# Last three chunks of a recurrent layer: second product over four banks with the next transposes inside it, small normalisation steps moved, last tiles apart

### What is the reference?

```python
# x: (8, 2048, 256); all matrices 256 x 256, w1 (1024, 256), w2 (256, 1024)
r = sigmoid(x @ Wr.T); k = x @ Wk.T; v = x @ Wv.T
scale = exp(t * log(sigmoid(decay)))              # t: position in the sequence
state = cumsum(k * v / clip(scale, 1e-10), axis=1) * scale
y = rmsnorm(r * state, ln_w) @ Wo.T
x1 = layernorm(x + y)                             # first normalisation
h = gelu(x1 @ (alpha1 * sign(w1)).T + b1)         # alpha: mean |w| of each row
out = layernorm(x1 + h @ (alpha2 * sign(w2)).T + b2)   # second normalisation
```

### Which lines change?

In the step of chunk 30, F2 takes all four tiles of a hidden block together, each into a bank of its own (`F2_four`), with the transposes of chunk 31 in two pairs within it; high and low halves of chunk 31's rows are made in two pairs of tiles (`x1h_halves`, `x1l_halves`). VectorE takes the low halves of chunk 31's rows before the statistics of chunk 29 (`zstats`), and it takes two small steps of chunk 31's first normalisation from GpSimd (`root_u_last`). In the step of chunk 29, F1 of one block instead of two stands before `sum_bounds`, ScalarE makes `yh` one GELU earlier, and GpSimd takes `y_scale` before `ysqs`. For chunk 31 the end of the second normalisation is done by tiles: GpSimd adds tile 0 (`z_first`), and tiles 2 and 3 each have their own moments and root.

```diff
--- before.py
+++ after.py
@@ -210,6 +210,7 @@
         s_xsq, s_xroot = sem("xsq_s"), sem("xroot_s")
         s_zst, s_zmv, s_zve, s_zrstd, s_zout = sem("zst_s"), sem("zmv_s"), sem("zve_s"), sem("zrstd_s"), sem("zout_s")
         s_zlast = sem("zlast_s")
+        s_zfirst, s_zve_tile, s_x1h_half = sem("zfirst_s"), sem("zve_tile_s"), sem("x1h_half_s")
         s_uneg, s_ushift = sem("uneg_s"), sem("ushift_s")
         s_zneg, s_zshift = sem("zneg_s"), sem("zshift_s")
         s_stored = [sem(f"stored_s{n}") for n in range(CPB)]
@@ -398,10 +399,10 @@
                 high(3)
                 low(3).then_inc(s_o, 1)
 
-            def T1(c, j, first):
+            def T1(c, j, first, tts=range(TT)):
                 if not first:
                     pe.wait_ge(s_gelu, HC * c)
-                for tt in range(TT):
+                for tt in tts:
                     pe.wait_ge(s_x1, TT * c + tt + 1)
                     last = transposes(ps_f[:, :, :], res[j], c, (tt,))
                 last.then_inc(s_t1, 1)
@@ -465,10 +466,7 @@
             def F2(c, left, pieces):
 
                 if 0 in pieces[0][0] and pieces[0][1].start == 0:
-                    if left > 2:
-                        pe.wait_ge(s_u, TT * c + 2 * TT)
-                    else:
-                        pe.wait_ge(s_zmul, 2 * c)
+                    pe.wait_ge(s_u, TT * c + 2 * TT)
                 for tiles, hcs in pieces:
                     for hc in hcs:
                         if tiles[0] == 0:
@@ -480,6 +478,29 @@
                                                         stop=(hc == HC - 1 and n == 1))
                     if tiles[-1] % 2:
                         last.then_inc(s_f2, 1)
+
+            def F2_four(c, j):
+
+                pe.wait_ge(s_zmul, 2 * c)
+                pe.wait_ge(s_u, TT * c + 2 * TT)
+
+                def products(tts, hc):
+                    pe.wait_ge(s_hl, HC * c + hc + 1)
+                    for tt in tts:
+                        for n, hh in enumerate((hid_hi, hid_lo)):
+                            last = nc.tensor.matmul(z_bank[tt], hh[:, hc, tt * P:(tt + 1) * P], w2T[:, :, hc, :],
+                                                    start=(hc == 0 and n == 0), stop=(hc == HC - 1 and n == 1))
+                    return last
+
+                for hc in range(HC - 3):
+                    products(range(TT), hc)
+                T1(c + 1, (j + 1) % CPB, False, (0, 1))
+                products(range(TT), HC - 3)
+                T1(c + 1, (j + 1) % CPB, False, (2, 3))
+                products((0, 1), HC - 2)
+                products((0, 1), HC - 1).then_inc(s_f2, 1)
+                products((2, 3), HC - 2)
+                products((2, 3), HC - 1).then_inc(s_f2, 1)
 
             def F2_last(c):
 
@@ -586,17 +607,16 @@
                 if left > 2:
                     F2(i, left, [((0, 2), range(0, HC))] + odd)
                 elif left > 1:
-                    F2(i, left, [((0, 2), range(0, HC))] + odd[:1])
-                    T1(i + 1, (j + 1) % CPB, False)
-                    F2(i, left, odd[1:])
+                    F2_four(i, j)
                 else:
                     F2_last(i)
+                early = 1 if left == 3 else 2
                 if left > 1:
-                    F1(i + 1, left - 1, range(0, 2), left > 2)
+                    F1(i + 1, left - 1, range(0, early), left > 2)
                 if left > 2:
                     pe.wait_ge(s_ms, i + 2)
                     sum_bounds(i + 2, left)
-                    F1(i + 1, left - 1, range(2, 3), True)
+                    F1(i + 1, left - 1, range(early, 3), True)
                     mid = HC - 2 if left > 3 else HC // 2 + 1
                     F1(i + 1, left - 1, range(3, mid - 1), True)
                     F1(i + 1, left - 1, range(mid - 1, mid), True, sums_of=i + 2)
@@ -605,7 +625,7 @@
                     if left > 3:
                         R(i + 3, False)
                 elif left > 1:
-                    F1(i + 1, left - 1, range(2, HC))
+                    F1(i + 1, left - 1, range(early, HC))
 
             steps_of(pe, prologue, step)
 
@@ -650,6 +670,13 @@
             def x1h(c, nth):
                 act.wait_ge(s_t1, nth)
                 nc.scalar.activation(flat(x1_hi), banks(ps_f[:, :, :]), ACT.Copy, scale=X1S).then_inc(s_x1h, 1)
+
+            def x1h_halves(nth):
+                for half, done_s in enumerate((s_x1h_half, s_x1h)):
+                    tts = slice(2 * half, 2 * half + 2)
+                    act.wait_ge(s_t1, nth + half)
+                    nc.scalar.activation(flat(x1_hi[:, tts]), banks(ps_f[:, :, :])[:, tts, :], ACT.Copy,
+                                         scale=X1S).then_inc(done_s, 1)
 
             def gelu(c, tiles=range(HC)):
                 for hc in tiles:
@@ -825,9 +852,9 @@
                     norm2(i, j)
                 elif left > 1:
                     if left > 2:
-                        gelu(i + 1, range(0, 3))
+                        gelu(i + 1, range(0, 2))
                         yh(i + 2)
-                        gelu(i + 1, range(3, 4))
+                        gelu(i + 1, range(2, 4))
                     for part in tile_groups(left - 1):
                         if part.start > 3 or left == 2:
                             gelu(i + 1, range(part.start, part.stop))
@@ -835,7 +862,7 @@
                             hh(i + 1, part)
                 if left == 3:
                     norm1(i + 2, b + (j + 2) // CPB, (j + 2) % CPB)
-                    x1h(i + 2, 2)
+                    x1h_halves(2)
                 if left < 4:
                     norm2(i, j, left == 1)
                 if left > 1:
@@ -945,6 +972,18 @@
                 nc.vector.scalar_tensor_tensor(out=x1_st[:, 1], in0=res[j][:, :, :], scalar=X1S,
                                                in1=x1_st[:, 0], op0=ALU.mult, op1=ALU.subtract).then_inc(s_x1l, 1)
 
+            def x1l_halves(c):
+                for half in range(2):
+                    tts = slice(2 * half, 2 * half + 2)
+                    if half:
+                        dve.wait_ge(s_x1h, c + 1)
+                    else:
+                        dve.wait_ge(s_x1h_half, 1)
+                    last = nc.vector.scalar_tensor_tensor(out=flat(x1_lo[:, tts]), in0=banks(ps_f[:, :, :])[:, tts, :],
+                                                          scalar=X1S, in1=flat(x1_hi[:, tts]), op0=ALU.mult,
+                                                          op1=ALU.subtract)
+                last.then_inc(s_x1l, 1)
+
             def x1l(c):
                 dve.wait_ge(s_x1h, c + 1)
                 nc.vector.scalar_tensor_tensor(out=flat(x1_lo), in0=banks(ps_f[:, :, :]), scalar=X1S,
@@ -967,11 +1006,12 @@
                                                in1=hid_hi[:, part, :], op0=ALU.mult,
                                                op1=ALU.subtract).then_inc(s_hl, part.stop - part.start)
 
-            def zmul(c, halves):
+            def zmul(c, halves, four=False):
                 for half in halves:
+                    src = (ps_r if half else ps_o)[:, 0:2, 0:D] if four else o_tok[:, 2 * half:2 * half + 2, :]
                     dve.wait_ge(s_f2, 2 * c + half + 1)
-                    nc.vector.tensor_tensor(z_t[:, 2 * half:2 * half + 2, :], o_tok[:, 2 * half:2 * half + 2, :],
-                                            alpha2_row[:, :, :], ALU.mult).then_inc(s_zmul, 1)
+                    nc.vector.tensor_tensor(z_t[:, 2 * half:2 * half + 2, :], src, alpha2_row[:, :, :],
+                                            ALU.mult).then_inc(s_zmul, 1)
 
             def zadd(c, j):
                 dve.wait_ge(s_zmul, 2 * c + 2)
@@ -982,27 +1022,46 @@
 
                 dve.wait_ge(s_x1b, 16 * c + 16)
                 dve.wait_ge(s_zneg, c)
-                for tts in ((0, 1), (2,), (3,)):
+
+                def scaled(tt):
+                    dve.wait_ge(s_f2, 2 * c + tt + 1)
+                    nc.vector.tensor_tensor(z_t[:, tt, :], z_bank[tt], alpha2_row[:, 0, :],
+                                            ALU.mult).then_inc(s_zmul, 1)
+
+                def added(tt):
+                    dve.wait_ge(s_zmul, 2 * c + tt + 1)
+                    nc.vector.tensor_tensor(res[j][:, tt, :], z_t[:, tt, :], res[j][:, tt, :],
+                                            ALU.add).then_inc(s_zadd, 1)
+
+                def spread(tt):
+                    nc.vector.bn_stats(z_st[:, tt, :], res[j][:, tt, :]).then_inc(s_zst, 1)
+
+                def moments(tts, made):
+                    dve.wait_ge(s_zst, TT * c + made)
+                    stand_alone(dve)
                     for tt in tts:
-                        dve.wait_ge(s_f2, 2 * c + tt + 1)
-                        nc.vector.tensor_tensor(z_t[:, tt, :], z_bank[tt], alpha2_row[:, 0, :],
-                                                ALU.mult).then_inc(s_zmul, 1)
-                    for tt in tts:
```

(96 more changed lines are left out.)

### What does the profiler show before the change?

One profiled execution on the slowest core, in us unless ns is written; L12 is line 12 of the kernel. 1 busy time (PEld: TensorE's weight loads), 2 busy tenths in 40 slices (PEclk: granted clock), 3 DMA queues, 4 the chain that ended last, 5 costly groups with the idle time before them and its releaser, 6 DMA issues.

```text
span 833.5 us, 16874 instructions
## 1 busy us (share of the span) xinstructions
PE 811.5 (97%) x5365; PEld 527.3 (63%) x5365; DVE 754.4 (91%) x1400; ACT 679.1 (81%) x971; POOL 335.0 (40%) x569
## 2 busy tenths in 40 slices
PE   6989999999999999999999999999999999999996
PEld 4555666666666666666666666666666666666663
DVE  6987999999999999999999999999999999999877
ACT  7886888888888888888888888888888888887775
POOL 3344333444333344333344333344433344433354
PEclk9999999999999999999999999999999999999999
DMA  8513553444553434554434554434454334444313
GB/s 247 104 30 77 128 114 90 99 103 101 126 126 81 103 93 101 126 126 90 107 80 107 120 126 101 100 80 108 113 126 107 94 87 109 106 101 101 77 26 101
DMA packets 169845, 86.27 MB, mean 103 GB/s; under 512 B 130144, under 2 KB 165472, under 8 KB 169824
## 3 DMA queue, kind: packets, MB, share of 16 engines
q1 hardware_dynamic: 148304, 52.97, 27.6%
q0 software_dynamic: 4608, 16.78, 10.4%
q10 hardware_dynamic: 16912, 16.26, 5.7%
HBM read 20.45 MB, written 16.78 MB: 45 GB/s over the span
## 4 chain that ended last, share of the span: by engine, by line
PE 90%; DVE 4%; ACT 2%; POOL 2%; DMA 1%; issue 1%; POOLq 0%; DVEq 0%; ACTq 0%; SPq 0%
PE ps_r L355 29%; PE ps_o L478 25%; PE ps_f L428 18%; PE ps_o L382 6%; PE ps_r L428 6%; PE ps_o L387 3%; PE ps_s L362 2%; DVE hid_lo L966 1%; DMA x_t<-x_st 1%; DMA x_in<-in_L_attn_x_dram 1%; ACT hid L657 0%; DVE u L917 0%; DVE u_st L925 0%; POOL root L1256 0%; ACT hid_hi L692 0%
## 5 line engine op out<-in xcount | busy, mean ns | idle before, releaser
L478 PE MATMUL ps_o<-w2T,hid_hi 128*128 128x256 f16 x992 | 218.9, 273 | 3.3 <-DVE hid_lo L966 2.9
L478 PE MATMUL ps_o<-w2T,hid_lo 128*128 128x256 f16 x992 | 218.8, 273 | 0.0
L355 PE MATMUL ps_r<-x_t,proj_hi 128*128 128x512 f16 x768 | 197.1, 379 | 1.4 <-DVE proj_lo L1042 1.2
L657 ACT ACTIVATE hid<-ps_f,b1c,f_scale 128x512 f32<-128x512 f32 x192 | 145.3, 774 | 54.7 <-PE ps_f L428 49.6
L428 PE MATMUL ps_f<-x_t,w1T 128*128 128x512 f16 x768 | 182.0, 379 | 2.3 <-DVE x_t L950 1.3
L1244 POOL TENSOR_TENSOR y_sqs<-y_sq 128x512 f32<-128x512 f32 x32 | 46.7, 1461 | 315.7 <-ACT y_sq L632 315.7
L966 DVE SCALAR_TENSOR_TENSOR hid_lo<-hid,hid_scale,hid_hi 128x1024 f16<-128x1024 f32 (+1 forms) x136 | 160.3, 1221 | 1.2 <-ACT hid_hi L692 0.6
L355 PEld LDWEIGHTS ps_r<-x_t,proj_hi 128*128 128x128 f16 x768 | 74.7, 98 | 91.3 <-issue 2.6
L692 ACT ACTIVATE hid_hi<-hid,hid_scale 128x2048 f16<-128x2048 f32 (+2 forms) x72 | 128.0, 1779 | 3.3
L428 PEld LDWEIGHTS ps_f<-x_t,w1T 128*128 128x128 f16 x768 | 75.0, 98 | 80.4 <-issue 2.6
L355 PE MATMUL ps_r<-x_t,proj_lo 128*128 128x512 f16 x384 | 114.2, 379 | 0.0
(11 more groups left out here) (176 smaller groups left out, 1380.4 us busy)
## 6 DMA issues: line engine op xcount, KB each, us to landing
x_in<-in_L_attn_x_dram SPq DMA_DIRECT2D x32, 512.0 KB, 3.9
res<-b_row POOLq DMA_DIRECT2D x32, 512.0 KB, 4.6
out_dram<-res ACTq DMA_DIRECT2D x31, 512.0 KB, 3.1
w_in<-in_L_ffn_w_dram SPq DMA_DIRECT2D x2, 1024.0 KB, 10.1
x_t<-x_st SPq DMA_TRANSPOSE x59, 4.3
b_row<-in_L_ffn_b_dram SPq DMA_DIRECT2D x1, 512.0 KB, 13.1
proj_in<-in_L_attn_Wk_dram SPq DMA_DIRECT2D x1, 256.0 KB, 5.2
proj_in<-in_L_attn_Wv_dram SPq DMA_DIRECT2D x1, 256.0 KB, 5.4
```

Of the source, the lines that this page charges most:

```text
L355: last = nc.tensor.matmul(ps_r[:, m, :], w[:, m, dc, ec * P:(ec + 1) * P], xx[:, :, dc, :], start=(n == 0), stop=(n == 3 * DC - 1))
L478: last = nc.tensor.matmul(o_tok[:, tt, :], hh[:, hc, tt * P:(tt + 1) * P], w2T[:, :, hc, :], start=(hc == 0 and n == 0), stop=(hc == HC - ...
L657: nc.scalar.activation(hid[:, hc, :], f1_bank[hc % NF], ACT.Gelu, bias=b1c[:, hc:hc + 1], scale=f1_scale[:, hc:hc + 1]).then_inc(s_gelu, 1)
```

### How long did it take before?

| | |
|---|---|
| median of 3 runs | 835.58 us (835.35 to 835.84) |
| span of the profiled execution | 833.5 us |
| busy: TensorE, VectorE, ScalarE, GpSimd | 97%, 91%, 81%, 40% |
| first product of F2 of chunk 30 starts | 800.48 us |
| transposes of chunk 31 | 807.69 us, 8 in 1.04 us |
| high half of chunk 31 (`x1h`) | 808.77 us, 1.02 us |
| F1 of chunk 31 starts | 811.19 us |
| ScalarE, last high half of chunk 31 | 820.04 us, 0.72 us |
| four tiles of one F2, 64 products (chunk 29) | 6.99 us |
| last product ends | 826.0 us |

### Faster or slower?

Change in run time: +0.52%.

The changed kernel took 839.83 us (median of 4 runs, 839.24 to 840.53) against 835.71 us before, +4.12 us; the ratio on record is 1.0052 with a 95% interval of 1.0038 to 1.0066 (here and below such a ratio can differ from the quotient of the two medians by up to 0.0003). The profiled execution has a span of 838.7 us against 833.5. It is the slowest of its four and the one before is the fastest of its own, so the traces lie 5.2 us apart where the medians lie 4.1.

A forecast was written before the change was run, and what follows sets the result against it. Chunk 31 was taken to set the end, its GELU waiting on ScalarE behind chunk 29's normalisations. +2.5 us of delay and -0.75 us from the tail gave about +1.7 us: 837.3 us, range 835.5 to 838.6.

The forecast's parts named there:

- right way: Whole kernel: slower, by about 1.7 us; chance 0.53 for slower by over 0.2%, 0.34 within 0.2%, 0.13 for faster.
- right main cause: VectorE, chunk 29: statistics now behind chunk 31's low halves end at about 809.7 us instead of 807.28, delaying GELU on ScalarE.
- a gain on VectorE that did not come: End of chunk 31: one addition moved to GpSimd, 0.4 us, and about half of the last normalisation and root saved.
- TensorE's gain: Chunk 31's first feed-forward product: could start at about 808.4 us instead of 811.2, but ScalarE can't use that.
- the delay of GELU: ScalarE, chunk 31: GELU starts at about 814.8 us instead of 812.29, 2.5 us carried to the end.
- the last transposes of chunk 31: TensorE, ahead of chunk 31's low halves: estimated at 806.4 us instead of 808.7.
- GpSimd's chain from the statistics to `z_shift`: GpSimd, chunk 29: 2.2 us before with VectorE idle, perhaps 2.7 with VectorE busy, so 812.3 us.
- without a gap from the first GELU to the last high half: ScalarE, chunk 31: busy without a gap in the kernel before, so the 2.5 us delay carries to the end.
- the tail's 0.75 us: End of chunk 31, done by tiles: 0.75 us counted as saved, after one more small addition per tile on VectorE.

### Why was the prediction wrong: right way and right main cause, but a stall and a slower clock left out, and a gain on VectorE that did not come?

**Main cause.** In the changed kernel VectorE takes the statistics of chunk 29 after the low halves of chunk 31 instead of before. ScalarE can't normalise chunk 29 without them, and GELU of chunk 31 stands behind that normalisation in ScalarE's queue. It started at 816.36 us instead of 812.29. With the old order alone put back the changed kernel took 835.22 us instead of 839.83; with the new order alone put into the kernel before, that took 841.87 us instead of 835.44 (the kernel before, measured again beside it). The Trainium skill, "PSUM — Partial Sum Buffer", section "Engine vs sequencer instructions", says that the queues of ScalarE, VectorE and GpSimd are strictly first in, first out. The trace agrees: ScalarE idled 5.44 us, until 813.75, though the operands of three blocks of GELU were ready by 812.

**Right: TensorE's gain would be lost.** The prediction said that F1, the first feed-forward product of chunk 31, would start sooner (808.4 us reckoned, 809.26 measured, 811.19 before) and that ScalarE couldn't use it. Both came so, though the start was 0.9 us later than reckoned.

**Too small: the delay of GELU, by a stall put at nothing.** Predicted was 2.5 us, measured 4.07. The step that failed first is the one at the head of that sum: the last transposes of chunk 31 were put at 806.4 us and ended at 807.67, and so the statistics, reckoned to end at 809.7, ended at 810.87. The prediction had no term for GpSimd's new order of `y_scale` and `ysqs` (the sum of squares that TensorE waits for). In fact `ysqs` took 2.18 us behind `y_scale` instead of 1.26 ahead of it, and TensorE stood 1.02 us. With that order alone put back the transposes ended at 806.52 and the statistics at 809.71, as reckoned, GELU started at 815.20 instead of 816.36, and the kernel took 838.55 us, 1.28 us less. GpSimd's chain from the statistics to `z_shift` took 2.84 us, near the 2.7 that were reckoned; 809.7 and 2.7 make 812.4, not the 812.3 of the prediction, which is 0.1 us of the rest.

**Missed: TensorE's clock.** That ScalarE works without a gap from the first GELU to the last high half was carried over from the kernel before, and so was its length. With an idle stretch of 5.18 us ahead, TensorE's granted clock was 0.50 from 818 to 822 us, which is the level of 1.2 GHz, and 12 products of F1 came slower than ScalarE wanted them; from the first GELU to the last high half it took 9.81 us instead of 8.47. With that stretch filled by 45 transposes that feed nothing the clock stayed at 1.00, this time was 8.46 us, and the kernel took 838.53 us, 1.30 us less. The Trainium skill, "TensorE: Matmul & The Clock Gate", section "What's actually happening", has the same two states, a slow one after idleness and 2.4 GHz when busy, and the trace agrees.

**Wrong: the tail's 0.75 us.** For the end of chunk 31, done by tiles, the prediction took half of the last normalisation with its root and one addition of 0.4 us off. From VectorE's first multiplication for chunk 31's end to the last normalisation it took 7.46 us in the changed kernel, 7.32 before. The addition handed to GpSimd ran beside VectorE's own, which took 0.79 us instead of 0.42, so nothing was won there. The last tile's separate root did shorten the way from its moments to the end, from 1.98 to 1.37 us, but the moments and small additions by tile put 0.75 us ahead of it (5.34 us to the last moments became 6.09). Only the last store gained, 0.5 us: the last of its three issues ended 0.37 us behind the last normalisation instead of 0.85, as it no longer stood behind another. The new tail alone in the kernel before took 835.11 us against 835.27, ratio 0.9996 (0.9987 to 1.0005), not to be told from no change.

**The sum in hindsight.** +2.5 and -0.75 made +1.7 us. In the two traces, 5.2 us apart, the terms are: GELU of chunk 31 +4.07 us, from there to the last high half +1.34 (the clock), to VectorE's first multiplication +0.16, to the last normalisation +0.14, to the end of the last store -0.51. Of the 4.07 the order of `ysqs` made 1.16. The medians are 4.1 us apart. With the old order of the statistics and of `ysqs` both put back a gain is left: 834.13 us against 835.27, ratio 0.9987 (0.9978 to 0.9996). Which of the other parts of the change makes it was not tried.

### What carries over to other kernels?

When an operation is moved back to let another go first, follow both to the next engine that works in order: here the one let forward was waiting for its own operand and gained nothing (it ended at 809.03 us, and at 809.02 with the old order), and the one put back held up the head of ScalarE's queue. Price every changed order on every engine, GpSimd's too; here two changed orders cost 4.6 and 1.1 to 1.3 us. Where a delay leaves TensorE idle, as for 5.18 us here, ask whether the products behind it come slower, and what waits for them.

### What did the runs show of the hardware?

In the three places below GpSimd or VectorE was slower while VectorE or GpSimd added two arrays. VectorE's timeline in the changed kernel:

```profile
792.18 1.23 DVE L1019 TENSOR_TENSOR res<-w_in,res 128x1024 f32<-128x1024 f32 x1
...
812.08 1.23 DVE L1019 TENSOR_TENSOR res<-w_in,res 128x1024 f32<-128x1024 f32 x1
...
829.46 0.79 DVE L1033 TENSOR_TENSOR res<-w_in,res 128x256 f32<-128x256 f32 x1
```

`ysqs` on GpSimd, from 792.35 us, took 2.18 us instead of 1.26; `z_neg`, from 812.50, took 0.86 instead of 0.20 and ended at 813.36, just behind the addition's end at 813.31; and VectorE's addition at 829.46 took 0.79 instead of 0.42 beside GpSimd's, which ran from 829.24 to 829.97. The Trainium skill, "SBUF — State Buffer", section "SBUF: two separate sides", calls the port pair that the two share an exclusive lock, held for a whole instruction, which VectorE takes when it has two inputs in SBUF and GpSimd's operation reads SBUF. The three cases agree with it, as in each the one that started second ended late. Where an old order put back took the overlap away, `ysqs` took 1.27 us and `z_neg` 0.20. No run here took the sharing away and left all else as it was.

TensorE's clock: with 5.18 us idle ahead of it, it was granted 0.50 from 818 to 822 us; idle for only 1.59 us at the same place, with the old order of the statistics, or with the stretch filled by transposes, it kept 1.00. The same idle time need not cost the same: with the old order of `ysqs` TensorE was idle for 5.18 us as well, was granted 0.84 from 818 to 822 us, and ScalarE needed 8.65 us from the first GELU to the last high half instead of 9.81.
